# Integers of the first twelve sequences transposed by DMA instead of TensorE, with a later wait for the second weight mean and for the last norm rows

## What was changed

The integers go to one of two buffers `xq` instead of one. SyncE issues a DMA transpose of each into its place in `xqT`, once GpSimd has written it, and the hidden tiles wait for the DMA's semaphores. TensorE no longer transposes the integers and ScalarE no longer copies them; the broadcast of the quantisation step remains on both, and its copy now counts 2. The bf16 identity is gone. TensorE's wait for the second weight's mean moves from ahead of step 5 to inside that step, ahead of its broadcast of the quantisation step. The last batch of norm rows (sequences 14 and 15) is transposed in step 11 instead of 10, and SyncE writes and reads it later in its order.

```diff
--- before.py
+++ after.py
@@ -51,7 +51,7 @@
 BY_DMA = 4
 XB = 3
 
-ROWS = {2: (4, 8), 4: (8, 14), 10: (14, 16)}
+ROWS = {2: (4, 8), 4: (8, 14), 11: (14, 16)}
 
 BY_PE = 12
 
@@ -101,7 +101,6 @@
         ones16 = sb("ones16", [P, P], F16)
         shift16 = sb("shift16", [P, P], F16)
         ident_h = sb("ident_h", [P, P], F16)
-        ident16 = sb("ident16", [P, P], BF16)
         conv = sb("conv", [P, 4 * NC_])
         gate_row = sb("gate_row", [1, 2])
         gate = sb("gate", [P, 2])
@@ -139,7 +138,7 @@
         shift2 = sb("shift2", [P, 1])
         xn2 = sb("xn2", [P, D])
         qa = sb("qa", [P, 4])
-        xq = sb("xq", [P, D], BF16)
+        xq = [sb(f"xq{i}", [P, D], BF16) for i in range(2)]
         xqT = sb("xqT", [P, KD * LAST * P], BF16)
         deq = sb("deq", [P, LAST * P])
         xs = sb("xs", [P, D])
@@ -170,7 +169,6 @@
         ps_maxT = ps_score[:, 0:KD * P]
         ps_uT = ps_av
         ps_o = ps_q
-        ps_xqT = ps_h[:, 0:128].bitcast(BF16)
         ps_deq = ps_h[:, 256:384]
         ps_xsT = ps_k
         ps_setup = ps_h[:, 0:4]
@@ -208,8 +206,9 @@
         x1_done, st2_done, mv2_done, var2_done, rstd2_done, xn2_done, amax_done, qstep_done, qrec_done, round_done = (
             sem("x1_done"), sem("st2_done"), sem("mv2_done"), sem("var2_done"), sem("rstd2_done"),
             sem("xn2_done"), sem("amax_done"), sem("qstep_done"), sem("qrec_done"), sem("round_done"))
+        xqT_in = [sem(f"xqT_in{i}") for i in range(2)]
         int_done, xq_ready, xq_done = sem("int_done"), sem("xq_ready"), sem("xq_done")
-        ones_done, ident16_done, sh2_done = sem("ones_done"), sem("ident16_done"), sem("sh2_done")
+        ones_done, sh2_done = sem("ones_done"), sem("sh2_done")
         norm_step, norm_ready, rows_ready, rows_done, rows_out = (
             sem("norm_step"), sem("norm_ready"), sem("rows_ready"), sem("rows_done"), sem("rows_out"))
         xT_in = [sem(f"xT_in{i}") for i in range(XB)]
@@ -300,6 +299,11 @@
             def write_rows(first, last, batches):
                 sp.wait_ge(rows_done, batches)
                 sp.dma_start(norm_dram[2 * first:2 * last, :], rows[0:2 * (last - first), :]).then_inc(rows_out, 16)
+
+            def turn_xq(d):
+                sp.wait_ge(int_done, d + 1)
+                sp.dma_start_transpose(xqT[:, :].rearrange("p (k n) -> p k n", n=LAST * P)[:, :, d * P:(d + 1) * P],
+                                       xq[d % 2][:, :]).then_inc(xqT_in[d % 2], 16)
 
             def load_rows(n, batches):
                 sp.wait_ge(rows_out, 16 * batches)
@@ -338,8 +342,10 @@
             load_rows(4, 1)
             load_rows(5, 1)
             load_c(8)
+            turn_xq(0)
             load_rows(6, 1)
             load_xT(7)
+            turn_xq(1)
             load_rows(7, 1)
             for n in range(8, NB):
                 if n + 1 < NB:
@@ -347,9 +353,14 @@
                 load_xT(n)
                 if n == 8:
                     write_rows(8, 14, 2)
-                if n == 14:
+                if n == 15:
                     write_rows(14, NB, 3)
-                load_rows(n, 2 if n < 14 else 3)
+                    load_rows(14, 3)
+                turn_xq(n - 6)
+                if n != 14:
+                    load_rows(n, 2 if n < 14 else 3)
+            for d in range(NB - 6, LAST):
+                turn_xq(d)
 
             def turn_zq(v):
                 sp.wait_ge(zq_done, v + 1)
@@ -447,7 +458,8 @@
                     gp.wait_ge(scaled_step, d - LAST + 1)
                     gp.tensor_scalar(xs[:, :], xn2[:, :], -ROUND, qa[:, 3:4], ALU.add, ALU.mult).then_inc(int_done, 1)
                     return
-                gp.tensor_scalar(xq[:, :], xn2[:, :], -ROUND, 1.0, ALU.add, ALU.mult).then_inc(int_done, 1)
+                wait(gp, xqT_in[d % 2], 16 * (d // 2))
+                gp.tensor_scalar(xq[d % 2][:, :], xn2[:, :], -ROUND, 1.0, ALU.add, ALU.mult).then_inc(int_done, 1)
 
             def dequantise(T):
                 G = T // NC_
@@ -701,11 +713,11 @@
                         mm = pe.transpose(ps_xsT[:, k * P:(k + 1) * P], xs[:, k * P:(k + 1) * P], ident[:, :])
                     mm.then_inc(xq_ready, 1)
                     return
+                if d == 2:
+                    pe.wait_ge(mean_done, 2)
                 if d == SUMS_STEP - 3:
                     pe.wait_ge(sum2_done, 1)
                 wait(pe, scaled_dve, dve_tiles(tiles_before))
-                for k in range(KD):
-                    pe.transpose(ps_xqT[:, k * P:(k + 1) * P], xq[:, k * P:(k + 1) * P], ident16[:, :])
                 pe.transpose(ps_deq, qa[:, 1:2].broadcast_to([P, P]), ident[:, :]).then_inc(xq_ready, 1)
 
             def w2_column_sums():
@@ -743,6 +755,8 @@
                          gp_tiles(T) if on_gp(T - 1) else dve_tiles(T))
                 else:
                     pe.wait_ge(xq_done, 2 * min(ints_before, LAST))
+                    for i in range(2):
+                        pe.wait_ge(xqT_in[i], 16 * SB * (G + 1) // 2)
                     if T >= TILES[NB - 1][0]:
                         pe.wait_ge(scaled_dve, dve_tiles(T))
                 for k in range(KD):
@@ -858,10 +872,8 @@
 
             step(2, lambda: weight_mean(0))
             pe.wait_ge(mean_done, 1)
-            pe.wait_ge(ident16_done, 1)
             step(3)
             step(4, lambda: weight_mean(1))
-            pe.wait_ge(mean_done, 2)
             step(5)
             pe.wait_ge(w1q_done, PIECES)
             for s in range(SB + 2, NB - 1):
@@ -1013,10 +1025,8 @@
                     act.activation(last_half(xsT_hi, d), ps_xsT.rearrange("p (k n) -> p k n", n=P),
                                    ACT.Copy).then_inc(hi_done, 1)
                     return
-                act.activation(xqT[:, :].rearrange("p (k n) -> p k n", n=LAST * P)[:, :, d * P:(d + 1) * P],
-                               ps_xqT.rearrange("p (k n) -> p k n", n=P), ACT.Copy).then_inc(xq_done, 1)
                 act.activation(deq[:, d * P:(d + 1) * P], ps_deq, ACT.Identity,
-                               scale=w_mean[:, 0:1]).then_inc(xq_done, 1)
+                               scale=w_mean[:, 0:1]).then_inc(xq_done, 2)
 
             def raw_copy(T):
                 act.wait_ge(h_ready, T + 1)
@@ -1379,7 +1389,6 @@
             dve.memset(smax[:, :], 0.0).then_inc(max_zero, 1)
             dve.memset(ones[:, :], 1.0).then_inc(ones_done, 1)
             norm_stats1(1)
-            dve.tensor_copy(ident16[:, :], ident[:, :]).then_inc(ident16_done, 1)
             dve.tensor_copy(ident_h[:, :], ident[:, :]).then_inc(ident_h_done, 1)
             dve.wait_ge(max_zero, 1)
             stats_of(2, 3)
```

## The computation

```python
def attention(q, k, v, Wq, Wk, Wv, Wo):          # 16 heads of 16
    scores = einsum('bhqd,bhkd->bhqk', heads(q @ Wq.T), heads(k @ Wk.T)) / sqrt(16)
    probs = softmax(scores, axis=-1)
    return merge(einsum('bhqk,bhkd->bhqd', probs, heads(v @ Wv.T))) @ Wo.T

def ffn(x, w1, conv_w, conv_b, w2):
    h = einsum('bsd,hd->bsh', act_quant(x), weight_quant(w1))        # hidden size 1024
    h = silu(depthwise_conv3(h, conv_w, conv_b))                     # along the sequence
    return einsum('bsd,hd->bsh', act_quant(h), weight_quant(w2))

x = x + tanh(g_xattn) * attention(layernorm(x), ctx, ctx, Wq, Wk, Wv, Wo)
x = x + tanh(g_ffn) * ffn(layernorm(x), w1, conv_w, conv_b, w2)
```

## Baseline

| what | value |
| --- | --- |
| time, median of 3 runs (lowest, highest) | 219.04 us (218.47, 219.22) |
| the profiled execution: its own time, its span | 220.62 us, 218.8 us |
| mean granted TensorE clock | 0.984 |
| busy share: TensorE, VectorE, ScalarE, GpSimd | 92%, 82%, 74%, 68% |
| busy of 10 us from 51 us: TensorE, VectorE, ScalarE, GpSimd | 8.77, 8.90, 6.48, 4.38 us |
| busy of 10 us from 91 us: the same | 10.00, 8.37, 9.48, 8.75 us |
| busy of 10 us from 101 us: the same | 9.30, 7.63, 8.43, 8.35 us |
| TensorE transposes of the integers (L708) | 24, 219 ns each from start to end |
| ScalarE copies to `xqT` (L1016) | 12, median 382 ns |
| ScalarE copies to `deq` (L1018) | 12, median 370 ns |

### Profiler output for the unedited kernel

How to read it: one execution, slowest core, us unless ns; L and a number is a source line. 1 busy time by engine, 2 the same in 40 slices (tenths; PEclk the granted TensorE clock), 3 DMA queues, 4 the chain that set the end, 5 groups by cost and what they waited for, 6 DMA issues and landing times.

```text
span 218.8 us, 6161 instructions
## 1 busy us (share of the span) xinstructions
PE 200.8 (92%) x2291; PEld 164.2 (75%) x2291; DVE 178.8 (82%) x385; ACT 161.1 (74%) x285; POOL 147.8 (68%) x219
## 2 busy tenths in 40 slices
PE   6899899999799999999899999999989859998875
PEld 6788778788687878888778888887757637887764
DVE  4358686988979888898778889898899889998962
ACT  2347566696677889999889999997989855984631
POOL 2720411852526667978889798897878898999970
PEclk9999999999999999999999999999999957999999
DMA  5999311303011020201101000000003225554952
GB/s 142 329 327 285 124 26 51 73 3 75 17 58 48 30 73 3 72 24 55 48 27 48 3 25 6 1 3 0 3 0 51 48 48 116 94 130 120 138 130 97
DMA packets 25664, 16.16 MB, mean 74 GB/s; under 512 B 14090, under 2 KB 25378, under 8 KB 25634
## 3 DMA queue, kind: packets, MB, share of 16 engines
q1 hardware_dynamic: 25634, 15.76, 28.0%
HBM read 10.50 MB, written 2.11 MB: 58 GB/s over the span
## 4 chain that ended last, share of the span: by engine, by line
PE 62%; POOL 11%; DVE 11%; issue 8%; DMA 4%; ACT 3%; SPq 0%; DVEq 0%; POOLq 0%; ACTq 0%
PE ps_score L645 8%; PE ps_proj L611 6%; PE ps_av L668 6%; PE ps_proj L690 6%; PE ps_max L655 6%; PE ps_proj L596 5%; PE ps_h L749 4%; PE ps_proj L587 4%; PE ps_proj L883 3%; POOL y L477 2%; DVE smax L1243 2%; DMA w1f<-w2f 2%; POOL w2f L465 2%; PE ps_av L678 2%; PE ps_score L619 2%
## 5 line engine op out<-in xcount | busy, mean ns | idle before, releaser
L1243 DVE TENSOR_REDUCE smax<-ps_max 128x8 f32<-128x1024 f32 x31 | 37.8, 1220 | 15.4 <-PE ps_max L655 12.7
L998 ACT ACTIVATE prob<-ps_score 128x1024 f32<-128x1024 f32 x32 | 32.6, 1020 | 11.3 <-PE ps_score L645 10.4
L477 POOL TENSOR_TENSOR y<-y,tap 128x508 f32<-128x508 f32 x30 | 39.0, 1302 | 0.9 <-DVE y L1300 0.6
L645 PE MATMUL ps_score<-Qs,KT 32*128 32x128 f32 x512 | 37.1, 282 | 1.6 <-DVE smax L1243 0.8
L645 PEld LDWEIGHTS ps_score<-Qs,KT 32*128 32x128 f32 x512 | 31.2, 186 | 8.9 <-issue 4.1
L655 PE MATMUL ps_max<-KT,QT 32*128 32x256 f32 x248 | 35.1, 400 | 0.0
L443 POOL TENSOR_SCALAR xn<-xn,qa 128x256 f32<-128x256 f32 x16 | 9.2, 572 | 24.7 <-DVE qa L1283 24.6
L1300 DVE SCALAR_TENSOR_TENSOR y<-hid,conv,y 128x508 f32<-128x508 f32 x24 | 22.2, 927 | 0.8 <-ACT y L1038 0.8
L655 PEld LDWEIGHTS ps_max<-KT,QT 32*128 32x128 f32 x248 | 21.1, 184 | 0.1
L465 POOL TENSOR_SCALAR w2f<-y,zmax 128x1024 f16<-128x1024 f32 x16 | 18.0, 1122 | 2.3 <-DVE zmax L1434 1.0
L1429 DVE TENSOR_REDUCE zmax<-y 128x1 f32<-128x1024 f32 x16 | 19.3, 1207 | 0.0
(11 more groups left out here) (149 smaller groups left out, 504.9 us busy)
## 6 DMA issues: line engine op xcount, KB each, us to landing
cin<-ctxT SPq DMA_DIRECT2D x16, 128.0 KB, 3.1
xres<-x SPq DMA_DIRECT2D x16, 128.0 KB, 4.8
out<-xres SPq DMA_DIRECT2D x16, 128.0 KB, 1.9
xT<-xT SPq DMA_DIRECT2D x12, 128.0 KB, 2.1
norm_bc<-norm_dram SPq DMA_DIRECT2D x12, 128.0 KB, 3.0
w1f<-w1T SPq DMA_DIRECT2D x1, 1024.0 KB, 7.6
w2f<-w2T SPq DMA_DIRECT2D x1, 1024.0 KB, 7.3
wk<-wkT SPq DMA_DIRECT2D x1, 256.0 KB, 3.0
```

The source lines that it names most:

```text
L477: gp.tensor_tensor(y3[:, :, 0:P - 1], y3[:, :, 0:P - 1], tap_buffer(T), ALU.add).then_inc(conv_gp, 1)
L645: mm = pe.matmul(ps_score[:, i * 512 + j * P:i * 512 + (j + 1) * P], KT[b % 3][rows, j * P:(j + 1) * P], Qs[rows, j * P:(j + 1) * P], star ...
L998: act.activation(prob[pair][:, :], ps_score[:, :], ACT.Exp, scale=DH ** -0.5).then_inc(exp_done, 1)
L1243: dve.tensor_reduce(dst, first_max(n, pair)[:, :].rearrange("p (g t e k) -> p g t e k", g=PG, t=KD, e=2), AX.X, ALU.max).then_inc(max_done, 1)
```

## A guess before measuring

The prediction took TensorE to bound the attention steps from the seventh on, and VectorE the first steps. Transposes 0.9, mean 0.1 and norm rows 0.1 us came off 219.0, giving 217.9 us, range 216.7 to 219.3.

## Timing with the edit

The kernel needs nearly the same time, 0.4% less.

| | before | after |
| --- | --- | --- |
| time, median of 19 runs each, taken in turn | 219.04 us | 218.52 us |
| lowest and highest | 218.47, 220.98 us | 218.00, 218.88 us |
| the profiled execution: its own time, its span | 220.62, 218.8 us | 218.36, 216.6 us |

The ratio is 0.996, with a 95% interval of 0.9942 to 0.9977: 0.9 us faster at its centre, 0.5 us by the medians. The two differ because the kernel before has two groups of executions, 12 near 218.9 us and 7 near 220.3 us, and the changed one has only one. The profile of before, at 220.62 us, is one of the long ones, so the two spans differ by more than the typical times.

A forecast was written before the change was run, and what follows sets the result against it.

The forecast's parts named there:

- eight TensorE-bound steps give back 0.11 us each: Attention steps from the seventh on: without the two integer transposes, TensorE's chain gets 0.11 us shorter per step, 0.9 us together.
- the next release, the shifted Q, already came 0.4 us after TensorE wanted it: First steps: the 1.1 us mean wait ends, but VectorE's ternary pieces set the time; 0 to 0.3 us gained, likeliest 0.1.
- the term of 0.1 us for them: Norm rows: their 0.6 us wait goes, but most returns waiting for ScalarE's copy, released by GpSimd at 110.80; 0.1 us gained.
- the rival: SyncE queue waits delay loads, or later norm rows hold up two Q projections: three 1 us hold-ups, 221.1 us; slower 0.14.
- The slack of the DMA transposes: Attention steps: the eighth sequence's integers are ready at 104.16 us, the hidden tiles reading them come near 110; wider block lands in 3.1.
- The tail should start earlier by the same amount: Tail after the attention steps: keeps its order and starts earlier by the amount gained before it.

## Review

### Why the prediction was right in its direction and range and wrong in its terms

The prediction gave 217.9 us in a range of 216.7 to 219.3, against 219.04 before; the changed kernel takes 218.52 us. It is faster, as forecast, by 0.4% (interval 0.2 to 0.6%). That the time lies so near the forecast is in part luck. The forecast had TensorE gain 1.1 us in the attention steps, and it gained 0.6: the mean gave more than was counted and the norm rows took back more than that. And the end of the long executions, which the forecast did not have, gave about 0.5 us more in the mean.

**Main cause of the measured outcome.** Two things, about equally large. First, TensorE reaches step 15 0.6 us earlier than before. Alone, the DMA transposes gave 0.79 us and the later wait for the mean 0.46; together they gave 1.11, mostly since 0.11 us of step 5 counts only once, and the later norm rows took 0.5 of it back. Second, the changed kernel has no long executions. Before, 7 of 19 executions took 219.8 to 221.0 us; in the profiled execution, a long one at 220.62 us, a DMA transpose of the second layer's integers landed in 5.1 instead of 3.1 us and TensorE waited 1.5 us for it, about what the long ones are longer by. Of the changed kernel's 19 none takes over 218.9 us. The short executions of before have a median of 218.89 us, so against them the gain is 0.37 us, somewhat less than the 0.6 us of the two traces, and the long ones, 1.4 us above them in 7 of 19 cases, give 0.5 us more in the mean.

**Transposes: 0.9 us forecast, 0.8 us alone, and for another reason than given.** The step that failed is "eight TensorE-bound steps give back 0.11 us each". With the DMA transposes as the only change TensorE gained 0.80 us by step 15: 0.11 or 0.12 in steps 5, 9, 11 and 13, and nothing in steps 6, 8, 10, 12 and 14. Step 7, in which the column sums of the second weight stand ahead of it, gave 0.32 us; two thirds of that is ScalarE's removed copy, since with TensorE's transposes put back unread the step still gave 0.22. Its first hidden tile waited for ScalarE's other copy, `deq`, which came behind the removed one. That wait in the kernel before (in the changed kernel it is 0.1 us):
```profile
PE ps_h L749 <- ACT deq L1018: 0.3, 1, 0.3
```
In steps 8, 12 and 14 TensorE comes 0.11 us earlier and then idles 0.10 to 0.12 us at the second hidden tile, until ScalarE has copied the first. In step 10 the Q projection waits 0.18 us for ScalarE's copy of the norm rows, where in the kernel before it began 0.06 us after the end of the instruction ahead of it; step 6 gives its gain back at its first scores, for a reason that was not followed. Step 8, ScalarE and then TensorE in the changed kernel (start us, us, instruction, idle before and what ended it):
```profile
89.86 0.60 ACT L999 ACTIVATE xn<-xres,shift,rstd 128x256 f32<-128x256 f32 x1 [0.50 <-POOL shift L444]
90.37 0.57 ACT L1034 ACTIVATE raw<-ps_h 128x512 f32<-128x512 f32 x1
```
```profile
90.51 0.39 PE L657 MATMUL ps_score<-Qs,KT 32*128 32x128 f32 x4
91.00 0.60 PE L763 MATMUL ps_h<-xqT,w1q 128*128 128x512 bf16 x2
```
The copy `raw` ends at 90.94 us and the tile starts at 91.00. The copy had to wait for the second norm, which idled 0.50 us for GpSimd's `shift`. The kernel before in the same step:
```profile
90.76 0.60 ACT L987 ACTIVATE xn<-xres,shift,rstd 128x256 f32<-128x256 f32 x1 [0.40 <-POOL shift L433]
91.27 0.58 ACT L1024 ACTIVATE raw<-ps_h 128x512 f32<-128x512 f32 x1
```
```profile
91.51 0.39 PE L645 MATMUL ps_score<-Qs,KT 32*128 32x128 f32 x4
91.90 0.60 PE L749 MATMUL ps_h<-xqT,w1q 128*128 128x512 bf16 x2
```
There ScalarE's wait was 0.40 us and the tile began without one: the two paths were within 0.1 us. A TensorE busy for 10.00 of 10 us said that it was on the path, not that nothing else stood right behind it. Putting the 24 transposes back, unread, took 0.33 us, not the 1.3 us that twelve times 0.11 would be.

**The mean: 0.1 us forecast, 0.46 us measured alone.** The step that failed is "the next release, the shifted Q, already came 0.4 us after TensorE wanted it". That wait is at 43 us, in step 3. The kernel before there, and then in step 5, where the wait for the mean acts:
```profile
42.99 0.38 PE L645 MATMUL ps_score<-Qs,KT 32*128 32x128 f32 x2 [0.42 <-DVE Qs L1251]
```
```profile
60.71 0.87 DVE L1251 SCALAR_TENSOR_TENSOR Qs<-ps_score,max_row,QT 128x256 f32<-128x256 f32 x2
```
```profile
62.10 0.38 PE L645 MATMUL ps_score<-Qs,KT 32*128 32x128 f32 x2
```
In step 5 the shifted Q is ready at 61.58 us and TensorE comes at 62.10: half a microsecond of slack behind a wait of 1.06 us. With the wait for the mean moved alone, TensorE starts step 5 1.13 us earlier, waits 0.80 us for the shifted Q, and keeps 0.46 us to step 15. That VectorE sets the time there was right; how far behind it was came from a row of another step.

**The norm rows: 0.1 us gained forecast, 0.5 us lost.** The step that failed is the term of 0.1 us for them, which has no price in the step that receives them. Its first half held: the 0.6 us wait for `norm_row` turned into a wait for ScalarE's copy `raw`, and step 10 gained 0.03 us. TensorE in the changed kernel, step 10:
```profile
108.80 0.28 PE L657 MATMUL ps_score<-Qs,KT 32*128 32x128 f32 x2
110.39 0.60 PE L763 MATMUL ps_h<-xqT,w1q 128*128 128x512 bf16 x2 [1.31 <-ACT raw L1034]
```
What was left out of the sum is the price in step 11, where the rows now go. There TensorE has no slack:
```profile
116.06 0.27 PE L587 MATMUL ps_proj<-ident,norm_row 128*4 128x128 f32 x1
116.17 0.38 PE L631 MATMUL ps_score<-ident,smax 128*128 128x128 f32 x2
116.39 0.27 PE L721 MATMUL ps_h<-ident,qa 128*128 128x128 f32 x1
116.94 1.13 PE L623 MATMUL ps_proj<-xT,wq 128*128 128x128 f32 x8 [0.28 <-ACT rows L978]
```
In step 11 the transpose of the rows and the wait for their copy, 0.28 us by the row, take back 0.46 us of the lead. In the prediction a hold-up by this copy stood only in the rival, at 1 us for each of three. With the rows back in step 10 and all else as changed the lead at step 12 was 1.01 instead of 0.48 us and the kernel took 218.23 us, though not beside the changed kernel: the better version of this change leaves the rows where they were.

**The slack of the DMA transposes held.** They land in 2.3 us (2.3 to 4.1), and no hidden tile waits for them. The least slack is that of the eighth sequence: it landed at 106.56 us, and the tile that reads it began at 107.39.

**"The tail should start earlier by the same amount" held, with 0.6 us for the amount; that it would stay the same otherwise did not.** The wait of 1.5 us stood in the kernel before, and I took it for part of every execution and did not ask whether the change touches it. TensorE there, before and then changed:
```profile
208.02 0.62 PE L895 MATMUL ps_h<-ident_h,w2f 128*128 128x128 f16 x8
210.18 1.03 PE L883 MATMUL ps_proj<-w2q,w1f 128*128 128x256 f16 x8 [1.54 <-DMA w1f<-w2f]
```
```profile
207.15 0.62 PE L907 MATMUL ps_h<-ident_h,w2f 128*128 128x128 f16 x8
207.60 1.04 PE L895 MATMUL ps_proj<-w2q,w1f 128*128 128x256 f16 x8
```
The long executions go with TensorE's transposes. Side by side on one chip they were 13 of 24 with the kernel before (one more took 222.32 us), 7 of 12 with only the mean moved and 7 of 12 with the transposes put back unread, but none of 13 in the two kernels without them, the one with the DMA transposes alone and the changed one with its norm rows back in step 10. Taking TensorE's transposes out removes them: that is shown. Whether by their work or by the length that they give to TensorE's program is not. The mechanism is likely, not shown: in all three profiled long executions a 16 KB block of instructions is fetched at 205.7 to 206.8 us, while the last transposes are under way, and in the five short ones after they have landed, at 208.1 us or later. No short execution of the kernel before was profiled. Lengthening TensorE's program by 48 instructions without touching the attention steps raised the changed kernel to 219.07 us, but its only profile is of the one execution in twelve that was shortest, and has the block at 208.1 us; shortening the program of the kernel before by 48, with the transposes kept, left none of 12 executions over 219.8 us, where 5 of 22 beside it were. Why the fetch meets the transposes in some executions of a kernel and not in others is open.

### What to carry to other kernels

An engine at 100% busy is worth its freed time only up to the next path; read how much idle time is left in front of the engine that releases it (here 0.1 us) before multiplying a saving by the number of steps. A wait from a list of waits belongs to one place in time: look up its start before using it beside another, and when work moves to a later step, price it in the step that receives it. And where a kernel's times lie in two groups, find out which group the profile is from, since a change can act on the share of the long ones.

### What the hardware showed that was not expected

A DMA transpose within SBUF lands late when an instruction block is fetched while it is under way. Without a fetch the 128x1024 f16 transposes land in 3.0 to 3.3 us, the 128x256 bf16 ones in 2.3 us; with one they took up to 5.3 and 4.4 us, and no transpose of the eight traces is over 0.25 us late without one. The same transfer changes with the block: in the changed kernel the tenth small one, issued at 123.13 us, met a block at 125.09 and landed in 4.11 us, and the twelfth met none and landed in 2.29. With TensorE's 24 transposes put back the blocks come at other times: the tenth was issued at 123.37, after its block had begun, and landed in 2.29 us, and the twelfth, issued at 141.68, met one at 143.60 and landed in 4.05. In the kernel with the transposes alone the eighth of the large ones was issued at 193.19 us, a block came at 195.94, and it landed in 4.88 us. The row of all twelve (issue time in the queue ns min/median/max, then the time to landing):
```profile
L367 SPq DMA_TRANSPOSE w1f<-w2f x12: 1231/1232/1779, 165.0 to 204.2; - x12
...
  PE ps_proj L893: 0.8, 1
...
DMA to landing us min/median/max: 3.0/3.0/4.9
```
Not each overlap does it, and where the border lies is open: blocks that came 2.47 to 2.62 us after the issue of a large transpose left it at 3.1 us, and others that came 2.63 to 2.74 us after it went with 4.8 to 5.1 us. The 8 KB blocks of queue 14, where they came alone, went with up to 0.6 us. The Trainium skill, Runtime: NRT & Kernel Launch, in its section on instruction fetch mechanics, says that the instruction memories are refilled in 16 KiB blocks of 256 instructions by DMA, and that crossing such a border is mostly hidden. The traces agree on the block, one for about 250 recorded TensorE instructions, and on its cost to TensorE itself, where no wait is put down to it; they differ on the rest, as the transposes beside it land up to 2.2 us late.
